# Third attention layer: the value product once per image, divided at its eviction; row tiles of two layers summed and normalised once

**Profile.** The page is one execution under the profiler, slowest core; times in us unless marked ns, Lnnn a source line. Parts: engine busy times, 40 slices in busy tenths (PEclk is TensorE's granted clock), DMA queues, the critical chain, the costliest instruction groups (busy, mean ns, idle before and its releaser), DMA issues. The chain is left out here.

```text
span 1222.7 us, 24048 instructions
## 1 busy us (share of the span) xinstructions
PE 896.5 (73%) x7886; PEld 708.0 (58%) x7886; DVE 798.6 (65%) x1837; ACT 635.5 (52%) x1922; POOL 587.1 (48%) x494
## 2 busy tenths in 40 slices
PE   4787868975999999998004663399999999997107
PEld 2555556854777777776002543378787878785106
DVE  6999964667688778886860000656676767665666
ACT  4899974565676666675001220655555555553101
POOL 4788861216455544554004886555555555552010
PEclk9899998995799999999555786599999999998558
DMA  8600000000000000000401334400000000000202
GB/s 266 156 0 0 0 2 1 0 1 1 1 2 1 0 0 0 0 1 10 129 5 50 58 54 58 109 1 1 2 1 0 0 0 0 0 2 1 69 2 74
DMA packets 44509, 32.28 MB, mean 26 GB/s; under 512 B 3102, under 2 KB 41278, under 8 KB 44454
## 3 DMA queue, kind: packets, MB, share of 16 engines
q1 hardware_dynamic: 38567, 27.13, 7.8%
q0 software_dynamic: 5888, 4.46, 2.7%
HBM read 18.57 MB, written 12.88 MB: 26 GB/s over the span
## 5 line engine op out<-in xcount | busy, mean ns | idle before, releaser
L545 POOL TENSOR_TENSOR arena<-arena 128x1024 f32<-128x1024 f32 x64 | 121.2, 1893 | 63.3 <-DVE arena L1208 62.7
L838 ACT ACTIVATE arena<-ps,arena 128x256 f32<-128x256 f32 x256 | 117.9, 473 | 48.2 <-DVE arena L1216 44.7
L916 ACT ACTIVATE arena<-ps,arena 128x256 f32<-128x256 f32 x256 | 117.9, 473 | 29.2 <-DVE arena L1402 15.0
L1880 PEld LDWEIGHTS ps<-arena 128*128 128x128 f32 x1024 | 120.7, 192 | 14.5 <-issue 11.5
L1880 PE MATMUL ps<-arena 128*128 128x128 f32 x1024 | 127.9, 278 | 0.1
L537 POOL TENSOR_TENSOR rrs<-rve,work 128x1 f32<-128x1 f32 x64 | 35.2, 550 | 182.4 <-DVE rve L1171 182.4
L1855 PE MATMUL ps<-arena,wdn 128*128 128x256 f32 x512 | 121.2, 380 | 1.2 <-ACT arena L916 1.2
L1855 PEld LDWEIGHTS ps<-arena,wdn 128*128 128x128 f32 x512 | 93.6, 190 | 12.2 <-issue 1.4
L614 POOL TENSOR_TENSOR arena<-wpost,arena 128x512 f32<-128x512 f32 x64 | 66.5, 1040 | 56.0 <-DVE arena L1394 55.9
L1402 DVE TENSOR_REDUCE arena<-ps 128x4 f32<-128x1024 f32 x64 | 77.7, 1214 | 16.2 <-PE ps L1855 16.2
L907 ACT ACTIVATE wdn<-ps 128x512 f32<-128x512 f32 x64 | 38.3, 598 | 89.7 <-PE ps L1880 89.6
(11 more groups left out here) (292 smaller groups left out, 2263.4 us busy)
## 6 DMA issues: line engine op xcount, KB each, us to landing
rows_d<-big SPq DMA_DIRECT2D x2, 2048.0 KB, 8.7
big<-sums_d SPq DMA_DIRECT2D x8, 512.0 KB, 7.2
big<-in_x SPq DMA_DIRECT2D x4, 512.0 KB, 9.1
sums_d<-wdn SPq DMA_DIRECT2D x1, 2048.0 KB, 10.7
sums_d<-tt SPq DMA_DIRECT2D x1, 2048.0 KB, 15.6
out<-wdn SPq DMA_DIRECT2D x8, 256.0 KB, 2.1
arena<-in_wup SPq DMA_DIRECT2D x8, 170.5 KB, 2.4
wdn<-in_wdn SPq DMA_DIRECT2D x1, 1360.0 KB
```

The lines of the kernel that those rows point to most:

```text
L545: pool.tensor_tensor(p2[:, u, :, :], p2[:, u, :, :], rc2[:, u, :].unsqueeze(2).broadcast_to([P, 4, HW]), ALU.mult).then_inc(l2["norm"], 1)
L838: act.activation(p2[:, u, h, :], ps[:, 2 * u + h // 2, (h % 2) * HW:(h % 2 + 1) * HW], ACT.Exp, bias=mx2[:, u, h:h + 1], accum_out=sm2[:, ...
L916: act.activation(p3[:, u, h, :], ps[:, 2 * u + h // 2, (h % 2) * HW:(h % 2 + 1) * HW], ACT.Exp, bias=mx3[:, u, h:h + 1], accum_out=sm3[:, ...
L1880: pe.matmul(ps[:, 4 + kt, t * P:(t + 1) * P], p3[:, pc % 2, t, kt * P:kt * P + P], mix3[:, pc % 2, t, :], start=True, stop=True).then_inc( ...
```

**Timings so far.**

| | us |
|---|---|
| median of 3 executions (1217.78 to 1219.88) | 1219.08 |
| the profiled execution's own time | 1224.54 |
| its span | 1222.7 |
| PE busy in the span | 896.5 (73%) |
| DVE busy | 798.6 (65%) |
| ACT busy | 635.5 (52%) |
| POOL busy | 587.1 (48%) |
| value products of the third layer (L1739), first and last start | 319.0 and 575.2 |
| the same, PE busy in 1024 records | 70.9 |
| transposes of the third layer (L1713), PE busy in 512 records | 76.4 |

**Reference program.**

```python
# third layer: 8 heads of width 16, 256 positions per image
scores = jnp.einsum('bnhd,bmhd->bhnm', q, k) * (1.0 / np.sqrt(d))
attn = jax.nn.softmax(scores, axis=-1)
vals = jnp.einsum('bhnm,bmhd->bnhd', attn, v).reshape(B, N, C)
out = vals @ w_proj + b_proj
return out + x
...
t = _to_tokens(x)
t = t + _L2_attn_ref(_ln_t(t), ...)      # third layer, attention
t = t + _L2_ffn_ref(_ln_t(t), ...)       # third layer, experts
t = t + _L3_attn_ref(_ln_t(t), ...)      # fourth layer, attention
t = t + _L3_ffn_ref(_ln_t(t), ...)       # fourth layer, experts
```

**Modification.** In the third layer the probabilities are no longer divided by their sums. The value product runs once per image on all 256 queries, from a buffer that holds the transposed exponentials of a whole image. GpSimd spreads the reciprocals of a row tile over the 16 channels of each head, TensorE transposes them, ScalarE copies them out of PSUM, and VectorE multiplies the product by them as it evicts it. The pipeline there has a depth of 11 steps in place of 7. In both attention layers the row sum is made once, into the stored sums, and the row is normalised once, into the small buffer; GpSimd copies it to the stored rows by a product with ones.

```diff
-ARENA = 11800
+ARENA = 15440
...
-        pT2 = take([P, 2, 8, P])
+        pT2 = take([P, 2, 2, H2, HW])
...
+        rx2 = take([P, 4, H2, D2])
+        rT2 = take([P, HW])
+        oT2 = take([P, HW])
...
+        def by_key(pc, pair):
+            q, h = pc // 2 % 2 * P, 4 * (pc % 2) + 2 * pair
+            return pT2[:, pc // 4, :, h:h + 2, q:q + P].rearrange("p t h q -> p h t q")
...
 # GpSimd
-                    pool.tensor_tensor(p2[:, u, :, :], p2[:, u, :, :], rc2[:, u, :].unsqueeze(2).broadcast_to([P, 4, HW]),
-                                       ALU.mult).then_inc(l2["norm"], 1)
-            by_chunks(pool, 5, l2_step)
+            def row_keep(call, tile):
+                if tile is not None:
+                    r, u = tile
+                    pool.wait_ge(rn["a"], NT * call + r + 1)
+                    pool.tensor_tensor(a0[:, bass.ds(r, 1), :].rearrange("p o c -> p (o c)"), ra[:, u, :], cst("ones"),
+                                       ALU.mult).then_inc(rn["kept"], 1)
...
+                    pool.tensor_tensor(rx2[:, u, :, :], cst("ones").rearrange("p (h d) -> p h d", d=D2),
+                                       rc2[:, u, :].unsqueeze(2).broadcast_to([P, H2, D2]), ALU.mult).then_inc(l2["rx"], 1)
+            by_chunks(pool, 10, l2_step)
...
             def l3_step(*at):
                 row_rs(1, row_tile(at[9]))
+                row_keep(1, row_tile(at[10]))
...
 # ScalarE
             def l2_v(b, u):
                 act.wait_ge(l2["v"], b + 1)
                 if not isinstance(b, int) or b >= 2:
-                    act.wait_ge(l2["pv"], 4 * b - 4)
+                    act.wait_ge(l2["pv"], b - 1)
...
+                if at[4] is not None and at[4][1] % 4 == 3:
+                    act.wait_ge(l2["pv"], 2 * at[4][0] + at[4][1] // 4 + 1)
+                    act.wait_ge(l2["oTs"], 2 * at[4][0] + at[4][1] // 4)
+                    act.activation(rT2[:, :], ps[:, 6, HW:512], ACT.Copy).then_inc(l2["rTs"], 1)
...
-                    act.activation(pT2[:, pc % 2, 0:4, :].rearrange("p t q -> p (t q)"), ps[:, 4, :], ACT.Copy).then_inc(l2["pTs"], 1)
+                    if pc % 4 == 0 and not first(b, 2):
+                        act.wait_ge(l2["pv"], b - 1)
+                    act.activation(by_key(pc, 0), ps[:, 4, :].rearrange("p (h t q) -> p h t q", h=2, t=2),
+                                   ACT.Copy).then_inc(l2["pTs"], 1)
...
 # VectorE, row helpers of both layers
-                dve.tensor_tensor(rt2[:, u, :], attention, x, ALU.add).then_inc(rn["t"], 1)
-                dve.tensor_tensor(tt[:, bass.ds(r, 1), :].rearrange("p o c -> p (o c)"), attention, x, ALU.add).then_inc(done, 1)
-                dve.wait_ge(rn["t"], n)
-                dve.bn_stats(rst[:, u, :], rt2[:, u, :]).then_inc(rn["st"], 1)
+                total = tt[:, bass.ds(r, 1), :].rearrange("p o c -> p (o c)")
+                dve.tensor_tensor(total, attention, x, ALU.add).then_inc(done, 1)
+                dve.wait_ge(done, r + 1)
+                dve.sem_inc(rn["st"], 1)
+                dve.bn_stats(rst[:, u, :], total).then_inc(rn["st"], 1)
...
-                    for dst in (a0[:, bass.ds(r, 1), :].rearrange("p o c -> p (o c)"), ra[:, u, :]):
-                        ins = dve.tensor_scalar(dst, rt2[:, u, :], rmv[:, u, 0:1],
-                                                rrs[:, u:u + 1], ALU.subtract, ALU.mult)
-                    ins.then_inc(rn["a"], 1)
+                        dve.wait_ge(rn["kept"], n - 2)
+                    dve.tensor_scalar(ra[:, u, :], tt[:, bass.ds(r, 1), :].rearrange("p o c -> p (o c)"), rmv[:, u, 0:1],
+                                      rrs[:, u:u + 1], ALU.subtract, ALU.mult).then_inc(rn["a"], 1)
...
 # VectorE, third layer
-                if odd4:
-                    r = 4 * prev4[0] + prev4[1] // 2
-                    dve.wait_ge(l2["pv"], 2 * r + 2)
-                    dve.wait_ge(l2["proj"], r)
-                    dve.tensor_copy(oT2[:, :], ps[:, 6, 0:P]).then_inc(l2["oTs"], 1)
+                if tile8 is not None and tile8[1] == 0:
+                    b = 2 * at[8][0] + at[8][1] // 4
+                    dve.wait_ge(l2["pv"], b + 1)
+                    dve.wait_ge(l2["rTs"], b + 1)
+                    dve.wait_ge(l2["proj"], tile8[0])
+                    dve.tensor_tensor(oT2[:, :], ps[:, 6, 0:HW], rT2[:, :], ALU.mult).then_inc(l2["oTs"], 1)
...
 # TensorE, third layer
+            def l2_pv(b, bu, x):
+                if x == 0:
+                    pe.wait_ge(l2["vs"], b + 1)
+                    pe.wait_ge(l2["pTs"], 4 * b + 4)
+                    pe.wait_ge(l2["pTd"], 4 * b + 4)
+                    if not first(b, 1):
+                        pe.wait_ge(l2["oTs"], b)
+                for kt in range(2):
+                    for g in range(4):
+                        ins = pe.matmul(ps[32 * g:32 * g + 32, 6, 0:HW], vp2[:, bu, kt, g, 32 * x:32 * x + 32],
+                                        pT2[:, bu, kt, 2 * g + x, :], start=(x == 0 and kt == 0), stop=(x == 1 and kt == 1))
+                if x == 1:
+                    pe.wait_ge(l2["rx"], 2 * b + 2)
+                    for qt in range(2):
+                        ins = pe.transpose(ps[:, 6, HW + qt * P:HW + (qt + 1) * P],
+                                           rx2[:, 2 * bu + qt, :, :].rearrange("p h d -> p (h d)"), ident)
+                    ins.then_inc(l2["pv"], 1)
...
+                if prev3 is not None and prev3[1] % 4 == 3:
+                    l2_pv(2 * prev3[0] + prev3[1] // 4, prev3[1] // 4, 0)
+                if at[4] is not None and at[4][1] % 4 == 3:
+                    l2_pv(2 * at[4][0] + at[4][1] // 4, at[4][1] // 4, 1)
                 if prev2 is not None:
-                    pe.wait_ge(l2["norm"], i + 1)
+                    pe.wait_ge(l2["exp"], 4 * i + 4)
...
-                    pe.matmul(ps[:, 7, 0:C], oT2[:, :], mat("p2"), start=True, stop=True).then_inc(l2["proj"], 1)
-                if prev3 is not None:
-                    for x, kt, y in ((x, kt, y) for x in range(2) for kt in range(2) for y in range(2)):
-                        h, g = 2 * y + x, 2 * gp + y
-                        ins = pe.matmul(ps[32 * g:32 * g + 32, 6, 0:P], vp2[:, bu, kt, g, 32 * x:32 * x + 32],
-                                        pT2[:, pc % 2, 2 * h + kt, :], start=(x == 0 and kt == 0), stop=(x == 1 and kt == 1))
-                    ins.then_inc(l2["pv"], 1)
+                    pe.matmul(ps[:, 7, 0:C], oT2[:, r2 * P:r2 * P + P], mat("p2"), start=True, stop=True).then_inc(l2["proj"], 1)
```

More of the change, by code:

```diff
@@ L217, in build @@
         raT = sb("raT", [P, P])
-        rn = {n: sem("rn_" + n) for n in ("t", "st", "mv", "ve", "rs", "a", "aT", "aTs", "lg", "lgs")}
+        rn = {n: sem("rn_" + n) for n in ("kept", "st", "mv", "ve", "rs", "a", "aT", "aTs", "lg", "lgs")}
         take = in_arena()
@@ L349, in build @@
         out3 = take([P, 2, 512])
-        f3 = {n: sem("f3_" + n) for n in ("sink", "col", "act", "token", "gathered", "xT", "xTs", "up", "y", "hot", "sum", "cnt", "t5",
-                                          "tr", "trs")}
+        f3 = {n: ff[n] for n in FF_END} | {n: sem("f3_" + n) for n in ("sink", "col", "act", "token", "gathered", "hot", "sum", "cnt",
+                                                                       "t5", "tr", "trs")}
         out_done = [sem(f"f3_out{u}") for u in range(2)]
@@ L423, in store_rows @@
             def store_rows(call):
-                sp.wait_ge(rn["a"], NT * (call + 1))
+                sp.wait_ge(rn["kept"], NT * (call + 1))
                 sp.dma_start(rows_d.rearrange(by_tile, p=P), big0[:, :].rearrange("p (t c) -> p t c", c=C)).then_inc(rows_stored, 16)
@@ L537, in row_rs, with l2_step @@
                     pool.tensor_tensor(rrs[:, u:u + 1], rve[:, u:u + 1], minus_half, ALU.pow).then_inc(rn["rs"], 1)
[L540 to L544, removed]
-                    pool.tensor_tensor(p2[:, u, :, :], p2[:, u, :, :], rc2[:, u, :].unsqueeze(2).broadcast_to([P, 4, HW]),
-                                       ALU.mult).then_inc(l2["norm"], 1)
-            by_chunks(pool, 5, l2_step)
+            def row_keep(call, tile):
[4 more added lines that the diff above has]
+                                       ALU.mult).then_inc(rn["kept"], 1)
+            def l2_step(*at):
+                row_rs(0, row_tile(at[9]))
+                row_keep(0, row_tile(at[10]))
+                tile = row_tile(at[1])
+                if tile is not None:
+                    r, u = tile[0], at[1][1] // 2
+                    pool.wait_ge(l2["rc"], 2 * r + 2)
+                    if not (isinstance(at[1][0], int) and r < 4):
+                        pool.wait_ge(l2["pv"], 2 * at[1][0] + at[1][1] // 4 - 1)
+                    pool.tensor_tensor(rx2[:, u, :, :], cst("ones").rearrange("p (h d) -> p h d", d=D2),
+                                       rc2[:, u, :].unsqueeze(2).broadcast_to([P, H2, D2]), ALU.mult).then_inc(l2["rx"], 1)
```

(58 more changed lines are left out.)

45 lines of the change are left out of this document (22 added, 23 removed).

**Estimate beforehand.** TensorE was taken to set the third layer's pace: 25 us from shorter images, plus 2 us from the fourth layer, less 1 us for the drain, made 26 us. Predicted 1193 us, range 1183 to 1206.

**After the run.** Change in run time: -0.47%.

The changed kernel takes 1214.25 us in the median of 15 executions (1206.49 to 1221.77), the kernel before 1219.51 us (1217.22 to 1223.94): a ratio of 0.9953, 95% interval 0.9931 to 0.9975. That is 5 us less, where 26 were predicted. Its executions lie 15 us apart, those of the kernel before 7 us. The profiled execution of it, at 1208.09 us, is one of its fastest; that of the kernel before, at 1224.54 us, is slower than all 15 of its own. An execution more than 1.5% above the fastest of its kernel counts as slow and is left out of every ratio here.

The account below looks back on a forecast made before the run.

Parts of the forecast that it names:

- shorter images in the third layer: Third layer: at 93% busy TensorE, an image goes from 16.1 us to about 14.5, 25 us over 16 images.
- TensorE's work: Third layer: value product 38 us less in half the calls, new transposes 5 us more, net 33 us less.
- The share of TensorE's time that stays busy: Third layer: TensorE falls from 95% to 93% busy, as in the fourth layer, giving images of about 14.5 us.
- The chain through the exponentials: Third layer: removing GpSimd's division between exponentials and transposes loosens a chain that had slack; no separate gain counted.
- The drain: End of the third layer's stage: a longer drain gives 1 us back.
- The row tiles: Both attention layers: VectorE loses one sum and normalisation a row tile, 20 us each; fourth layer counted 2 us of shorter waits.
- The rival of the prediction: Third layer: ScalarE's later wait delays exponentials some 2 us an image beyond what TensorE frees, so 1250 us; slower 0.04.

**Why the prediction was wrong, point by point.**

The prediction was 1193 us (1183 to 1206) for a measured 1214.25: the way was right, the size was not. Its sum was 25 us from shorter images in the third layer, 2 us from the fourth, 1 us back for the longer drain at the stage's end.

**TensorE's work: right within 3 us.** The value product of the third layer was priced at 38 us less and measured 36.6 us less (70.9 to 34.3 us); the new transposes at 5 us more, measured 7.0. That is 30 us net, 1.85 us an image, where 33 were counted. That a call of 256 columns costs no more than one of 128 did was right as well; with 128 columns a call over four strips of the array, in a trial, a record took 34 ns, so the old 71 ns belonged to small calls on two strips.

**The share of TensorE's time that stays busy: the step that failed.** The prediction took it from the fourth layer, whose value product has the same form: 93%, and so 14.5 us an image in place of 16.1. Measured were 90% and 15.7 us in place of 16.5: 0.8 us less and not 1.6. (The sum was loose as well: 95% of 16.1 us less 33 us in 16 images is 13.2 us of work, and at 93% that makes 14.2 us, not 14.5.) The main cause of the small gain is that two holds, both of them waits for VectorE, came to set the pace as soon as TensorE had less to do:

- TensorE's query and key products of the next image wait until VectorE has read the router logits of an earlier row tile out of the same PSUM bank, about 1 us (9.5 us in the ten images where the trace shows it). Before, the value product of a chunk stood between the two on TensorE and covered the wait; the product per image has moved to other steps.
- VectorE takes the reciprocals of a chunk, and once an image the mask, ahead of the maxima of the next chunk. The reciprocals wait for ScalarE's exponentials, the mask for ScalarE's copy of the queries behind them, and the next exponentials wait for those maxima. So a chunk's exponentials and the next chunk's maxima do not overlap. The order is that of the kernel before, where GpSimd divided by the reciprocals; in the changed kernel nothing needs them so early.

Each hides behind the other. With the logits moved to another bank alone an image took 15.6 us (the kernel 1218.3 us); with the maxima put first alone it took 15.6 us too (1208.5 us, by shorter first images); with both it took 14.6 us, TensorE was busy 57 of 60 us, and the kernel took 1191.3 us, 29 us less than the kernel before. An image is then 1.9 us shorter than before, as much as TensorE was freed of: the freed time was real, and the schedule round it could use less than half of it. That 1191 us lies near the 1193 predicted for the change as it stood is partly luck, as the parts differ: images from 16.5 to 14.6 us, a drain of 22 us and not 16, nothing from the row tiles. What the two alterations alone would give the kernel before was not measured; its TensorE was busy 57 of 60 us, so at most 3 us in 60.

**The chain through the exponentials: read as slack.** The prediction said that taking GpSimd's division out loosens a chain that had slack. It did not follow the chain once round: exponentials 1.93 us, reciprocals, maxima 1.22 us, which makes 3.4 us a chunk at the least, 4.3 with the mask and up to 4.8 where ScalarE first waits for TensorE, against 15.7 / 4 = 3.9 us a chunk in the end. So there was no slack left once TensorE had less to do. Taking the division out did shorten this round, and by something that nobody counted: VectorE's mask, two calls an image in the round, went from 1063 to 351 ns a call (lines in the last section).

**The clock: not in the sum at all.** In some executions the granted clock of TensorE falls to half (1.2 of 2.4 GHz) inside the third layer, and an image hit by it takes 21.4 us and not 15.5. Two traces of the changed kernel, at 1208.1 and 1209.8 us, have no such stretch between 340 and 540 us. Of three kernels whose images take the same 15.4 to 16.1 us at full clock, traces show one such stretch at 1215.1 us (value product in calls of 128 columns), one at 1216.5 us (its calls ordered by pairs of strips) and three at 1226.6 us (the change without its row-tile part); each image hit is 5 to 6 us longer. Over the 15 executions of the changed kernel the mean clock falls from 0.880 at 1206.5 us to 0.863 at 1221.8 us. So its median lies 8 us above its fastest execution, and that of before, whose trace shows only two short falls of 1.8 us each, 2 us (1219.5 and 1217.2). No slower execution of the changed kernel itself has a trace, so this part is argued from its relatives. Before a fall TensorE had been busy 13.9 of 15.5 us, but the same stood in the changed kernel without a fall. With both holds taken away, at 57 of 60 us busy, the one trace has no such stretch and the four executions lie 4 us apart. Why the clock falls in one place and not in another stays open, as no run changed that alone. The Trainium skill, in "TensorE: Matmul & The Clock Gate" under "What's actually happening", says that a clock gate passes half or all of the pulses by how busy TensorE has been recently. The rows agree with the two levels: 1.00 in the images of 15.5 us, and 0.50 from 490 to 500 us in the execution of 1215.1 us.

**The drain: right in kind, six times too small.** From the last scores to the last logits it took 15.3 us and takes 21.8, since both row tiles of the last image now wait for the product of the whole image. The prediction allowed 1 us. This is read from the two traces; no run shortened it, and its last part runs at half clock.

**The row tiles: nothing, where 2 us were hoped for.** With one sum and one normalisation a row tile, and nothing else changed in the kernel before, the ratio was 1.0009 (0.9995 to 1.0023); the rest of the change without that gave 0.9958, as much as the whole change. VectorE's saved sums and normalisations were not on the path in either layer.

**The rival of the prediction**, that the later wait of ScalarE for the value product would cost more than TensorE frees: that did not happen, as an image became 0.8 us shorter. A wait of ScalarE for the end of that product did arise, 1.3 us an image, but in its copy of the transposed reciprocals, and with both holds taken away it is still there at 14.6 us an image. TensorE stays near the limit even so: with half of every value product made twice more, 1.9 us an image, an image took 1.5 us longer and the kernel 1242.2 us.

Summed for undisturbed executions: 16 images at 0.8 us less are 13 us; the stage's start, from its first to its fourth query product, went from 44.0 to 37.8 us, which is 4 us more than that (in a second trace 38.5); the drain gives 6.5 back; and the fourth layer's scores take 315.7 in place of 315.3 us. That leaves 10 us, and the fastest executions lie 11 us apart (1217.2 and 1206.5). The medians lie only 5 us apart; the rest is the wider spread.

**What to carry to other kernels.**

When the busiest engine loses work, what its old schedule covered comes to light: list, for each thing that moves, the wait that it stood in front of, and follow each round of engines once about, in their order of instructions, before taking a busy share from a neighbour stage. If taking one wait away changes nothing, try it together with the next one, as two holds of about the same length can hide each other. An instruction whose result is no longer urgent should leave the front of its engine's queue in the same change.

**What the runs showed of the hardware that was not expected.**

A matmul record on strips of 32 columns took 71 ns with 128 columns on two strips in turn, 34 ns with 128 columns on four strips, and 67 ns with 256 columns on either. The Trainium skill, in "TensorE: Matmul & The Clock Gate" under "Part 3: Packing small matmuls", says that matmuls at several tile positions run in the array at the same time; the 34 ns against 71 ns for the same 128 columns agree, and with 256 columns no gain from two strips to four shows.

A stretch of half clock came in one execution and not in another after 15.5 us that look alike in both (118 records, 13.87 and 13.85 us busy). The two kernels differ in the row tiles alone.

VectorE's mask of the queries, a multiplication of 128x256 by a constant, went from 1063 to 351 ns a call with the change, though its instruction is the same (groups by line, 300 to 582 us, before and after):

```profile
L1135 DVE TENSOR_SCALAR arena<-arena,const 128x256 f32<-128x256 f32 x31 | 31.8, 1063 | 6.5 <-ACT arena L812 6.5
```

```profile
L1161 DVE TENSOR_SCALAR arena<-arena,const 128x256 f32<-128x256 f32 x30 | 9.3, 351 | 3.0 <-ACT arena L832 3.0
```

Here is one image of the kernel before, GpSimd's division above, both mask calls below:

```profile
425.63 1.89 POOL L545 TENSOR_TENSOR arena<-arena 128x1024 f32<-128x1024 f32 x1 [1.47 <-DVE arena L1208]
426.16 1.77 DVE L1135 TENSOR_SCALAR arena<-arena,const 128x256 f32<-128x256 f32 x2 [0.61 <-ACT arena L812]
```

The first call of the two took 1.51 us and ended 0.15 us after the division; the second, with GpSimd idle, took 0.34 us. With the row tiles' change alone, which leaves the division in, the mask took 1014 ns a call from 340 to 540 us; with the third layer's part alone, which takes it out, 350 ns. The maxima, which VectorE reads from PSUM, took 1.2 us beside a division as well as without one.
